# Splitting row maxima on VectorE, more score banks at the end, and a silu built from the exponential

## What was changed

VectorE splits the maxima instead of GpSimd, and one turn of a stage earlier in the list (in the last turn of the stage before). In the last two stages the key scores use five banks in place of two, and the order of the last group's banks and value products is another. The silu, before one ScalarE function on four tiles in the last stage, becomes exp(-max(f, -87)) on ScalarE and then add 1, reciprocal and multiply on VectorE, a batch of 128x512 at a time, from stage 14 on. The output rows of batches 0 to 2 are finished by VectorE alone in stages 14 and 15. The last two key blocks of the last group get their triangle by a matmul that adds the mask, not from GpSimd.

```diff
+    S2_LAST = ((0, 1, 2, 3, 4), (5, 7), (6, 8), (9,), ())
...
     S1_BANKS, S2_BANKS = 3, 2
+    WIDE = K - 2
+    WIDE_BANKS = S1_BANKS + S2_BANKS
...
-        place("split", k, k - 1, 0)
+        place("split", k, k - 2, 4)
...
-    for k in range(K):
+    for k in range(K - 2):
         place("weigh", (k, 0), k + 1, 0)
-        for kb in ((1, 2, 3) if k < K - 1 else (1, 3, 2)):
-            place("weigh", (k, kb), k + 1, 2 if k < K - 1 else 0)
-        place("copy_o", k, k + 1, 3 if k < K - 1 else 0)
-        place("oT", k, k + 1, 4 if k < K - 1 else 0)
+        for kb in (1, 2, 3):
+            place("weigh", (k, kb), k + 1, 2)
+        place("copy_o", k, k + 1, 3)
+        place("oT", k, k + 1, 4)
+    for kb in range(QT):
+        place("weigh", (K - 2, kb), K - 1, 0)
+    for kb, stage, turn in ((0, K - 1, 3), (1, K - 1, 4), (3, K - 1, 4), (2, K, 0)):
+        place("weigh", (K - 1, kb), stage, turn)
...
-    for b in range(B):
-        place("gate", b, K - 2, 1 + b)
-    place("silu", 0, K, 0)
-    for b in range(B - 1):
-        place("attT", b, K - 2 + b // 2, 4 if b % 2 else 1)
-        place("proj", b, K - 2 + (b + 1) // 2, 1 if b % 2 else 4)
-        place("finish", b, K, 1)
+    for b, turn in enumerate((1, 2, 3, 4)):
+        place("gate", b, K - 2, turn)
+    for b, (stage, turn) in enumerate(((K - 2, 2), (K - 2, 3), (K - 2, 4), (K - 1, 0))):
+        place("decay", b, stage, turn)
+    place("attT", 0, K - 2, 1)
+    place("proj", 0, K - 2, 2)
+    place("silu", 0, K - 2, 2)
+    place("finish", 0, K - 2, 3)
+    place("attT", 1, K - 2, 3)
+    place("proj", 1, K - 2, 4)
+    place("silu", 1, K - 2, 4)
+    place("attT", 2, K - 2, 4)
+    place("finish", 1, K - 1, 0)
+    place("copy_o", K - 2, K - 1, 0)
+    place("proj", 2, K - 1, 1)
+    place("silu", 2, K - 1, 1)
+    place("oT", K - 2, K - 1, 2)
+    place("finish", 2, K - 1, 2)
+    place("silu", 3, K - 1, 3)
+    place("copy_o", K - 1, K, 0)
+    place("oT", K - 1, K, 0)
 
     def stage_order(k):
 
         order = []
         for turn in range(ROUNDS):
-            second = [("s2", k * S2N + S2_ITEMS.index(i)) for i in S2_ROUNDS[turn]] if 0 <= k < K else []
+            second = [("s2", k * S2N + S2_ITEMS.index(i)) for i in (S2_LAST if k == K - 1 else S2_ROUNDS)[turn]] if 0 <= k < K else []
...
+        decay = [slot_xT[:, b * S:(b + 1) * S] for b in range(B)]
...
-        mx_parts = sb("mx_parts", [P, 2, G, 3, QT], BF16)
-        mx_rest = sb("mx_rest", [P, G, QT])
+        mx_parts = sb("mx_parts", [P, 2, 2, GP, 3, QT], BF16)
+        mx_rest = sb("mx_rest", [P, 2, GP, QT])
...
+        def scores_bank(n):
+
+            if n < WIDE * S2N:
+                return s2_bank[n % S2_BANKS]
+            return (s2_bank + s1_bank)[(n - WIDE * S2N) % WIDE_BANKS]
+
+        def pe_masks(k, i):
+
+            return k == K - 1 and i >= 2 * G
...
-                    if n == bank + 1:
+                    if n == bank + 1 and not pe_masks(k, n - 1):
...
-            def split_maxima(k):
-
-                par = k % 2
-                pool.wait_ge(s1_free, (k + 1) * S1N)
-                if k >= 2:
-                    wait_full(pool, f"maxT{k - 2}")
-                m = mx[:, par].rearrange("p a j t -> p (a j) t")
-                high, mid, low = (mx_parts[:, par, :, c, :] for c in range(3))
-                nc.gpsimd.tensor_copy(high, m).then_inc(max_step, 1)
-                pool.wait_ge(max_step, 3 * k + 1)
-                nc.gpsimd.tensor_tensor(mx_rest[:, :, :], m, high, ALU.subtract).then_inc(max_step, 1)
-                pool.wait_ge(max_step, 3 * k + 2)
-                nc.gpsimd.tensor_copy(mid, mx_rest[:, :, :]).then_inc(max_step, 1)
-                pool.wait_ge(max_step, 3 * k + 3)
-                nc.gpsimd.tensor_tensor(low, mx_rest[:, :, :], mid, ALU.subtract).then_inc(max_split, 1)
-
-            def add_x(b):
-
-                pool.wait_ge(rows_gated, b + 1)
-                tiles = slice(b * QT, (b + 1) * QT)
-                nc.gpsimd.tensor_tensor(y_out[b], y_out[b], x_sb[:, tiles, :].rearrange("p t d -> p (t d)"), ALU.add)\
-                    .then_inc(y_ready[b], 1)
...
-                nc.scalar.activation(probs[:, k % 2, S2_ITEMS[at], :], s2_bank[n % S2_BANKS][:, :], ACT.Exp,
+                nc.scalar.activation(probs[:, k % 2, S2_ITEMS[at], :], scores_bank(n)[:, :], ACT.Exp,
...
-                elif kind == "silu":
-                    for b in range(B):
-                        act.wait_ge(gated, b + 1)
-                        nc.scalar.activation(fg[:, b * QT:(b + 1) * QT, :], fg[:, b * QT:(b + 1) * QT, :], ACT.Silu)\
-                            .then_inc(silu_ready, 1)
+                elif kind == "decay":
+                    act.wait_ge(gated, arg + 1)
+                    nc.scalar.activation(decay[arg], decay[arg], ACT.Exp, scale=-1.0).then_inc(decay_ready, 1)
...
-                if n >= S2_BANKS:
+                since = n - WIDE * S2N
+                if S2_BANKS <= since < WIDE_BANKS:
+                    pe.wait_ge(s1_free, K * S1N)
+                elif since >= WIDE_BANKS:
+                    pe.wait_ge(s2_free, n - WIDE_BANKS + 1)
+                elif n >= S2_BANKS:
                     pe.wait_ge(s2_free, n - S2_BANKS + 1)
-                pt = s2_bank[n % S2_BANKS]
+                pt = scores_bank(n)
...
-                                          stack[rows, b, g * GP + j, 0, kb * P:S], start=True, stop=True,
+                                          stack[rows, b, g * GP + j, 0, kb * P:S],
+                                          start=(at == 0 or not pe_masks(k, i)), stop=not pe_masks(k, i),
                                           skip_group_check=True)
+                if pe_masks(k, i):
+                    diag = pt[:, :].rearrange("p (c w) -> p c w", c=GP)[:, :, 0:P]
+                    mm = nc.tensor.matmul(diag, maskneg, identb[:, :].rearrange("p (o q) -> p o q", o=1)
+                                          .to_broadcast([P, GP, P]), start=False, stop=True, skip_group_check=True)
...
-                pe.wait_ge(masked, 4 * k + (1, 2, 4, 3)[kb])
+                if not (kb == 2 and k == K - 1):
+                    pe.wait_ge(masked, 4 * k + (1, 2, 4, 3)[kb])
...
-                if half is None:
-                    m = s1_bank[b]
-                    pe.wait_ge(s1_free, K * S1N)
-                else:
-                    m = take(share("proj", b, half)[0])
+                name = share("proj", b, half)[0]
+                m = take(name)
...
+            def split_maxima(k):
+
+                par = k % 2
+                dve.wait_ge(s1_free, (k + 1) * S1N)
+                if k >= 2:
+                    wait_full(dve, f"maxT{k - 2}")
+                m = mx[:, par]
+                high, mid, low = (mx_parts[:, par, :, :, c] for c in range(3))
+                nc.vector.tensor_copy(high, m).then_inc(max_step, 1)
+                dve.wait_ge(max_step, 3 * k + 1)
+                nc.vector.tensor_tensor(mx_rest[:, :, :, :], m, high, ALU.subtract).then_inc(max_step, 1)
+                dve.wait_ge(max_step, 3 * k + 2)
+                nc.vector.tensor_copy(mid, mx_rest[:, :, :, :]).then_inc(max_step, 1)
+                dve.wait_ge(max_step, 3 * k + 3)
+                nc.vector.tensor_tensor(low, mx_rest[:, :, :, :], mid, ALU.subtract).then_inc(max_split, 1)
...
-                nc.vector.tensor_tensor(v, v, weight, ALU.mult).then_inc(gated, 1)
-
-            def gate_rows(b):
-
-                dve.wait_ge(s_full, b + 1)
-                dve.wait_ge(silu_ready, b + 1)
-                tiles = slice(b * QT, (b + 1) * QT)
-                nc.vector.tensor_tensor(y_out[b], s1_bank[b][:, :], fg[:, tiles, :].rearrange("p t d -> p (t d)"),
-                                        ALU.mult).then_inc(rows_gated, 1)
+                nc.vector.tensor_tensor(v, v, weight, ALU.mult).then_inc(gate_step, 1)
+                dve.wait_ge(gate_step, b + 1)
+                nc.vector.tensor_scalar(decay[b], v.rearrange("p t d -> p (t d)"), FLAT, None, ALU.max).then_inc(gated, 1)
+
+            def apply_silu(b):
+
+                v = fg[:, b * QT:(b + 1) * QT, :].rearrange("p t d -> p (t d)")
+                dve.wait_ge(decay_ready, b + 1)
+                nc.vector.tensor_scalar(decay[b], decay[b], 1.0, None, ALU.add).then_inc(silu_step, 1)
+                dve.wait_ge(silu_step, 2 * b + 1)
+                nc.vector.reciprocal(decay[b], decay[b]).then_inc(silu_step, 1)
+                dve.wait_ge(silu_step, 2 * b + 2)
+                nc.vector.tensor_tensor(v, v, decay[b], ALU.mult).then_inc(silu_ready, 1)
...
-                    gate_rows(arg)
+                    finish(arg, None)
```

More of the change, by code:

```diff
@@ L19 @@
 DROPPED = 1.0e6
+FLAT = -87.0
 def attention_moe_block(nc, x, qk_w, qk_b, v_w, cproj_w, resid_gain, skip_gain, centre_gain, gate_w, w1, w2, out):
@@ L162, in attention_moe_block @@
                 uses.append("route")
-            elif kind in ("maxT", "slotT", "res", "resT", "oT", "cum", "attT"):
```

(19 more changed lines are left out.)

## The program it belongs to

```python
xn = layernorm(x)                                  # x: 4 x 512 x 128; 16 heads of 8
q, k = split(xn @ qk_w + qk_b); v = xn @ v_w
attn = softmax(causal(q @ k.T / sqrt(8)))
s = ((resid_gain * attn + skip_gain * eye - centre_gain * uniform) @ v) @ cproj_w
# 16 experts, one for each token, 160 slots each; weight = the winning probability
f = weight * (relu(dispatch(xn) @ w1[e]) @ w2[e])   # 0 for a dropped token
out = x + s * silu(f)
```

## The kernel as it stood

| | |
|---|---|
| median of 3 runs | 259.82 us (257.84 to 268.13) |
| the profiled execution | 260.11 us |
| its span, and mean granted TensorE clock | 258.4 us, 0.946 |
| TensorE matmuls busy | 215.7 us (83%) |
| VectorE busy | 175.6 us (68%) |
| ScalarE busy | 135.8 us (53%) |
| GpSimd busy | 123.2 us (48%) |

### One profiled run, no edit

The page is one execution under the profiler, slowest core; times in us unless marked ns, Lnnn a source line. Parts: engine busy times, 40 slices in busy tenths (PEclk is TensorE's granted clock), DMA queues, the critical chain, the costliest instruction groups (busy, mean ns, idle before and its releaser), DMA issues.

```text
span 258.4 us, 4832 instructions
## 1 busy us (share of the span) xinstructions
PE 215.7 (83%) x1662; PEld 114.5 (44%) x1664; DVE 175.6 (68%) x517; ACT 135.8 (53%) x276; POOL 123.2 (48%) x217
## 2 busy tenths in 40 slices
PE   5897596977997998999989898989899887858862
PEld 1465221222663745565646454655452332324531
DVE  5693975668466576768776767567789869815253
ACT  4265000168574566563756475537656764737740
POOL 7004177777085425822262213330727888842314
PEclk9999757699999999999999999999999999989995
DMA  6739511108930504259324333292001110100005
GB/s 175 234 86 240 167 51 41 53 20 238 205 95 1 153 14 122 81 127 247 93 73 96 111 84 84 73 232 66 4 29 35 34 41 22 43 11 0 4 0 162
DMA packets 29257, 23.58 MB, mean 91 GB/s; under 512 B 3201, under 2 KB 26130, under 8 KB 29202
## 3 DMA queue, kind: packets, MB, share of 16 engines
q1 hardware_dynamic: 28176, 21.20, 31.8%
q0 software_dynamic: 1024, 2.07, 2.7%
q10 hardware_dynamic: 34, 0.01, 0.0%
HBM read 13.40 MB, written 4.72 MB: 70 GB/s over the span
## 4 chain that ended last, share of the span: by engine, by line
PE 48%; POOL 19%; DVE 12%; issue 11%; ACT 8%; DMA 1%; POOLq 0%; ACTq 0%; DVEq 0%
PE o_bank L888 10%; PE mi_bank L941 7%; PE s_bank L861 7%; PE mi_bank L931 6%; POOL xn L530 5%; POOL slot_rows L522 4%; ACT probs L685 4%; POOL probs L563 4%; PE mi_bank L750 3%; PE s_bank L824 3%; DVE s_bank L1181 2%; PE s_bank L838 2%; DMA x_sb<-in_L_attn_x 1%; DVE rest L1064 1%; PE mi_bank L906 1%
## 5 line engine op out<-in xcount | busy, mean ns | idle before, releaser
L685 ACT ACTIVATE probs<-s_bank 128x512 f32<-128x512 f32 x160 | 87.1, 599 | 52.1 <-PE s_bank L861 51.9
L1181 DVE CUSTOM_DVE_ANT_0 s_bank<-s_bank,causal 128x384 f32<-128x384 f32 (+1 forms) x128 | 78.0, 645 | 30.5 <-PE s_bank L824 29.4
L563 POOL TENSOR_SCALAR_AFFINE_SELECT probs<-probs 128x512 f32<-128x512 f32 x64 | 40.7, 650 | 85.6 <-ACT probs L685 85.5
L824 PE MATMUL s_bank<-stack 64*128 64x512 bf16 (+3 forms) x256 | 56.1, 317 | 3.9 <-DVE mx L1181 3.6
L861 PE MATMUL s_bank<-stack 64*128 64x128 bf16 (+3 forms) x256 | 47.6, 302 | 3.4 <-ACT probs L685 2.4
L888 PE MATMUL o_bank<-probs,v_aug 128*9 128x256 f32 (+3 forms) x512 | 41.3, 443 | 0.0
L1185 DVE TENSOR_REDUCE mx<-s_bank 128x2 f32<-128x512 f32 (+1 forms) x64 | 32.7, 553 | 0.5 <-PE s_bank L838 0.3
L861 PEld LDWEIGHTS s_bank<-stack 64*128 64x128 bf16 x256 | 14.7, 94 | 32.2 <-ACT probs L685 20.8
L824 PEld LDWEIGHTS s_bank<-stack 64*128 64x128 bf16 x256 | 19.9, 95 | 17.7 <-DVE mx L1181 10.4
L931 PE MATMUL mi_bank<-slot_xT,w_sb 128*128 128x160 f32 x128 | 22.8, 312 | 5.0 <-DVE onorm L1198 3.6
L941 PE MATMUL mi_bank<-hid,w_sb 128*128 128x160 f32 x128 | 21.2, 309 | 3.1 <-DVE rest L1064 2.4
(11 more groups left out here) (135 smaller groups left out, 258.9 us busy)
## 6 DMA issues: line engine op xcount, KB each, us to landing
w_sb<-in_L_ffn_w SPq DMA_DIRECT2D x32, 256.0 KB, 3.1
stack<-parts SPq DMA_DIRECT2D x24, 256.0 KB, 5.1
slot_sb<-slot_rows SPq DMA_DIRECT2D x5, 256.0 KB, 3.7
result_rows<-slot_sb SPq DMA_DIRECT2D x5, 256.0 KB, 3.1
x_sb<-in_L_attn_x SPq DMA_DIRECT2D x4, 256.0 KB, 4.4
stack<-mx_rows SPq DMA_DIRECT2D x64, 3.0 KB
out<-w_sb SPq DMA_DIRECT2D x3, 256.0 KB, 2.3
slot_rows<-in_L_attn_x SPq DMA_DIRECT2D x1, 256.0 KB, 8.0
```

The source lines that it names most:

```text
L563: nc.gpsimd.affine_select(out=v, in_=v, compare_op=ALU.is_ge, fill=0.0, base=0, pattern=[[0, G], [1, P]], channel_multiplier=-1).then_inc( ...
L685: nc.scalar.activation(probs[:, k % 2, S2_ITEMS[at], :], s2_bank[n % S2_BANKS][:, :], ACT.Exp, scale=SCALE).then_inc(s2_free, 1)
L824: mm = nc.tensor.matmul(pt[:, j * w:(j + 1) * w] if len(blocks) > 1 else pt[:, 0:w], stack[rows, b, g * GP + j, 0, qt * P:(qt + 1) * P], s ...
L1181: nc.vector.tensor_tensor_reduce(bank, bank, causal[:, S - w:S], 1.0, NEG, ALU.add, ALU.max, mx[:, k % 2, half, j, qt:qt + 1]).then_inc(s1 ...
```

## Expected

TensorE was taken to bound the middle, waiting at the end on GpSimd, then the last group's chain; VectorE becomes the limit in the last two stages. Sum: 259.8 - 4 + 6.7 - 0.7 = 261.8 us, between 252 and 269.

## Timing with the edit

New time over old: 1.094, so slower.

| | before | after |
|---|---|---|
| median time, 10 runs each | 262.38 us (257.84 to 268.13) | 284.44 us (281.73 to 287.44) |
| the profiled execution, its span | 260.11 us, 258.4 us | 285.16 us, 282.6 us |
| mean granted TensorE clock | 0.946 | 0.912 |
| VectorE busy | 175.6 us | 219.1 us |
| GpSimd busy | 123.2 us | 105.0 us |

The change makes the kernel slower: the ratio after to before is 1.094, 95% interval 1.087 to 1.101. Some executions of either kernel fall into a slower state, and the ratios in this document leave them out while the medians do not: without them the two medians are 259.8 and 284.3 us, 24.5 us apart. 261.8 us were predicted, between 252 and 269.

What follows compares the result with a forecast made beforehand.

Steps and rivals of the forecast that it cites:

- The gain of 4 us ahead of the last stages: Up to 225 us, removing most of TensorE's 11.9 us of waiting for GpSimd's split outweighs VectorE's added work: net about 4 us.
- 0.9 us a group for the split: In each of 16 groups, VectorE's four small split instructions cost about 0.9 us, partly ahead of normalisations for which TensorE waits.
- The reciprocals: Last two stages: 2.9 us per reciprocal of 512; VectorE needs 29 us where 22.3 were available, last copy starts 6.7 later.
- the rows: Final rows after the last copy: gain some 0.7 us, as GpSimd's additions no longer run beside the 1.03 us addition.
- Five banks and earlier products: Last two stages: five banks and earlier value products shorten TensorE's path, and VectorE becomes the limit there.
- The strongest way to the other side: Reciprocal of 512 costs 0.7 us, VectorE fits, TensorE's savings stand: 252.5 us; chance of faster by over 2% was 0.25.
- 8 ns an element: Opposite case in the last stages: a reciprocal at this price would give 268 us; slower by over 2% had chance 0.32.

## Looking back

### Why the prediction was wrong

The main cause of the measured outcome is twofold, and each half was run by itself. The split of the maxima, put on VectorE at the head of a stage's last turn, makes the kernel 9.0 us slower alone (270.41 against 261.36 us). The rest of the change makes it 11.8 us slower alone (273.16 us), and taking out only the four reciprocals of 128x512 takes 13.2 us off the whole change (one run). The two halves together are 20.8 us of the 24.5 us that the ratio of 1.094 stands for; where the other 3.7 us come from stays open.

**The gain of 4 us ahead of the last stages: wrong, and this is the step that failed.** The prediction held that TensorE's 11.9 us of waiting for GpSimd would go and that VectorE's extra instructions would cost less than that, for "a net gain of about 4 us" up to the normalisation of group 12, where the last stages begin. The wait did go. But that normalisation ended 17.1 us later, an error of 21 us in a sum that missed by 22.6. The prediction named the danger ("partly ahead of normalisations for which TensorE waits") and gave it no price. The profile before showed what the price hangs on: TensorE already waited for the normalisations (3.6 us in four waits) and for the q/k remainders (2.4 in two). With the split alone these two became 12.3 and 5.4 us. That it is the place was shown by moving the same four instructions. The three stretches of each kernel, and its time, in us:

| the split | first normalisation ends | from it to group 12's | behind it | median time |
|---|---|---|---|---|
| on GpSimd (before) | 75.8 | 149.4 | 33.2 | 261.36 |
| VectorE, in front in the last turn | 74.2 | 166.1 | 28.0 | 270.41 |
| the same, GpSimd's instructions short | 71.8 | 158.6 | 28.7 | 260.87 |
| VectorE, behind in the last turn | 71.9 | 152.8 | 29.4 | 255.78 |
| VectorE, one turn later | 69.1 | 151.6 | 29.4 | 251.74 |

Over the twelve groups of the middle column the place in front costs 14.5 us against one turn later, 1.2 us a group, where a split in front takes 1.5 us (24.4 us in 16 groups): most of its length is paid each time. It is paid in two ways. Against the kernel before, TensorE is idle for 8.0 us more in that stretch and busy for 8.7 us more with the same matmuls, since its granted clock, at 2.4 GHz throughout before, stood at 1.2 GHz for some 17 us in all (0.95 of full on average), as for 3 us behind a wait of 3.97 us. The prediction had no term for that.

The gain that was forecast was there, but not where the change put the split: one turn later, group 12's normalisation ended 4.5 us earlier than before, and the kernel took 251.74 us, 3.7% less. How it came about was not as forecast. 6.7 us were won ahead of the first normalisation, where GpSimd's first splits had stood behind its scatters, and 2.2 us were lost from there to group 12. Of the 11.9 us of waits only 8.6 us lay ahead of group 12 at all; the wait of 3.3 us at 228.9 us did not.

**0.9 us a group for the split: too small.** It measured 1.6 us (25.8 us in all). Alone an instruction takes 0.17 us; but the last turn is also where GpSimd masks and fills, and VectorE's small cast waited there until GpSimd's instructions had ended, once 2.67 us. With most of GpSimd's masking left out and its fills cut in pieces, the kernel with the split alone fell from 270.41 to 260.87 us.

**The reciprocals: the step held, with a price somewhat too low.** The slope between rows of 4 and 12 elements, 5 ns an element, gave 2.7 us, with 2.9 us taken; 3.35 us were measured, 6.25 ns an element from 4 to 512. VectorE was to need 29 us between the two points in which it had 22.3. It was busy for 29.3 us there and took 30.7; behind them the rows gained 1.2 us (10.9 to 9.7), where 0.7 were forecast. So the last stages were to grow by 6.0 us (6.7 less 0.7) and grew by 7.1. The Trainium skill, "VectorE: DVE Perf Modes", section "First, the fixed hardware budget", says that the reciprocal is an iterative division with a repeat count of 8; if each repeat took a cycle of the page's 0.96 GHz, 512 elements would take 4.3 us, as an estimate. The trace, at 3.35 us, does not bear out eight cycles an element, and the measurement decides.

**Five banks and earlier products: a gain that does not show.** The prediction let them shorten TensorE's path. With the reciprocals out, VectorE was no longer full, and yet the kernel took 271.28 us (one run), as much as with the split alone. Which of the parts gives back what another brings was not tried.

**The strongest way to the other side was the wrong one.** It made all hang on the reciprocal's price. (Its sums are also a little off: 259.8 - 4 - 3 - 0.7 is 252.1 us, not 252.5, and 8 ns an element gives about 267 us, not 268.) A second rival was left out: that the split delays every last turn by its own length. By the prediction's own 0.9 us a group this is 11.7 us up to group 12 in place of a gain of 4, and 259.8 + 11.7 - 3.3 + 6.0, about 274 us, as an estimate.

### What to carry to other kernels

Work moved to another engine is priced by what stands behind it in that engine's list: look up which of those pieces another engine waits for, and count most of the added length once for each round (1.2 of 1.5 us here). The same work was worth 3.7% one turn later and cost 3.3% where it was put, so try the place before judging the move. Add what a long wait does to TensorE's clock: here it cost as much as the added idle time. And an expensive instruction swapped for a cheap one on another engine (a reciprocal of 512 elements at 3.35 us for one ScalarE function at 0.6 us) has to fit into the idle time of that stretch, not of the whole span.

### What the runs showed of the hardware that was not expected

Some of VectorE's instructions waited for GpSimd's: a cast of 128x16 from SBUF to SBUF took 0.17 us alone and 2.67 us beside two fills. Others did not. An instruction of VectorE that reads PSUM ran beside the same fill at its own length (0.75 us), and so did, right behind it, a product of two SBUF operands of 128x16 (0.17 us):

```profile
103.78 0.17 DVE L1195 TENSOR_TENSOR recg<-rec,gains 128x16 f32<-128x16 f32 x1
```

A subtraction of two SBUF operands, 0.17 us alone, took 0.55 us beside GpSimd's select on `probs`, which reads SBUF, and ended with it (at 106.04 and 106.02 us). The Trainium skill, "SBUF — State Buffer", section "SBUF: two separate sides", says that VectorE and GpSimd share one pair of ports as an exclusive lock, which the first to start holds for a whole instruction, and that VectorE needs it in its two-port modes, or with two SBUF inputs when GpSimd's instruction reads SBUF. On which instructions wait, the trace agrees. It differs in how long: the cast began beside the first fill, which ended at 103.68 us, and waited through the second one too. A cut into pieces did not help either: beside sixteen fills of 0.31 us in a row, a cast that began near the end of the first eight ended only after the last, 2.42 us later.
